# Attention with a two-stage post-norm feed-forward: residual sums ahead of the relus, and the last two tiles normalised and read in parts

### Which function is being tuned?

```python
# x: (8, 2048, 1024); Wq, Wk, Wv: 1024 x 1024; biases left out here
def attn(x):
    logits = einsum('bik,bjk->bij', x @ Wq, x @ Wk)       # causal: j > i is -inf
    probs = softmax(logits, axis=1) / sqrt(1024)           # over the queries i
    return x + einsum('bij,bjv->biv', probs, x @ Wv)
def ffn(x):                                                # M = 64, INNER = 16
    h = relu((x @ Win + bin_)[..., None] * W1 + b1)
    return (einsum('btmh,mh->btm', h, W2) + b2) @ Wout + bout
x = layernorm(x + attn(x))
x = layernorm(x + ffn(x))
```

### What does the change do?

- Steps 0 to 11: VectorE calls `resid` ahead of `vrelu`.
- Steps 12 to 15: `norm2` stands ahead of `sev` instead of behind `smax`; `ffn_t` goes one or two matmuls later into the second half of the read.
- Tile 14: `resid` in two halves with batch-norm statistics (`resid_part`, `moments`, `root`), as tile 15 had it.
- Tile 15: read in parts of 512, 384 and 128 columns, the last into the bank that `ffn_o(15)` uses later; `ffn_o(13)`, `ffn_t(14)`, `ffn_g(14)` and `ffn_o(14)` stand between matmuls of that read.
- The second normalisation of tiles 12 and 13 goes from VectorE to ScalarE, as tile 14's was already.

```diff
-TQ = {12: 0, 13: 0, 14: 0, 15: 2, 16: 5}
+TQ = {12: 0, 13: 1, 14: 2, 15: 2}
...
+        def at(it, c):
+            return BASE[SLOT["o", 15]] if c == 896 else BASE[SLOT["r", it]] + c
...
             def read_v(it, vt, lo, hi):
...
-                    into(k, (vY, it + 1))
+                    into(k, (vY, it + 1) if it < 14 else (vRh, 2))
...
-                if it == 15 and vt == 0 and hi == 16:
+                if it >= 14 and vt == 0 and hi == it + 1:
                     ins.then_inc(pRh, 1)
+
+            def read_c(it, c, w, lo, hi):
+                b = at(it, c)
+                for jc in range(lo, hi):
+                    o = COFF[jc] + (it - jc) * 128
+                    ins = t.matmul(ps[:, b:b + w], P[:, o:o + 128],
+                                   V[:, jc * VS + c:jc * VS + c + w],
+                                   start=(jc == 0), stop=(jc == it))
+                if hi == it + 1:
+                    ins.then_inc(pRh if c + w < D else pR, 1)
...
-            for s in range(LATE, NT + 1):
+            for s in range(LATE, NT):
...
+            read_v(15, 0, 0, 7)
+            ffn_o(13)
+            read_v(15, 0, 7, 12)
+            ffn_t(14)
+            read_v(15, 0, 12, 16)
+            read_c(15, 512, 384, 0, 9)
+            ffn_g(14)
+            read_c(15, 512, 384, 9, 16)
             ffn_o(14)
+            read_c(15, 896, 128, 0, 16)
+            read_s(15)
             ffn_t(15)
             ffn_g_last(15)
             ffn_o(15)
...
             def sev(it):
-                v.wait_ge(aRs, it + 1)
+                if it < 14:
+                    v.wait_ge(aRs, it + 1)
+                else:
+                    v.wait_ge(aRt, it - 13)
...
-            def resid_half(it, h):
-                if h == 0:
+            def resid_part(it, n, c, w):
+                if n == 0:
                     v.wait_ge(sXs[it % NXS], 16 * (it // NXS + 1))
-                    v.wait_ge(pRh, 1)
+                if c + w < D:
+                    v.wait_ge(pRh, it - 13 + n)
                 else:
                     v.wait_ge(pR, it + 1)
-                v.scalar_tensor_tensor(half(xsl(it), h), half(xsl(it), h), 2.0,
-                                       half(pair(SLOT["r", it]), h),
+                m = 2 * (it - 14) + n
+                v.scalar_tensor_tensor(xsl(it)[:, c:c + w], xsl(it)[:, c:c + w], 2.0,
+                                       ps[:, at(it, c):at(it, c) + w],
                                        ALU.mult, ALU.add).then_inc(vRh, 1)
-                v.wait_ge(vRh, h + 1)
-                v.bn_stats(bst[:, 0, 6 * h:6 * h + 6], half(xsl(it), h)).then_inc(vBn, 1)
+                v.wait_ge(vRh, m + 1)
+                v.bn_stats(bst[:, it - 14, 6 * n:6 * n + 6],
+                           xsl(it)[:, c:c + w]).then_inc(vBn, 1)
...
             for s in range(LATE):
+                if s >= 2:
+                    resid(s - 2)
                 if s >= 3:
                     vrelu(s - 3)
-                if s >= 2:
-                    resid(s - 2)
                 if s >= 4:
                     zpre(s - 4)
...
-            for s in range(LATE, NT + 1):
+            for s in range(LATE, NT):
                 resid(s - 2)
                 zpre(s - 3)
+                norm2(s - 4)
                 sev(s - 2)
                 vrelu(s - 2)
-                if s < NT:
-                    smax(s, 0)
-                norm2(s - 4)
-                if s < NT:
+                smax(s, 0)
+                if s < 15:
                     gev(s - 2)
                     scale(s)
-            resid_half(15, 0)
-            resid_half(15, 1)
-            moments(0)
+            resid_part(14, 0, 0, 512)
+            resid_part(14, 1, 512, 512)
+            moments(0, 2, 2)
+            gev(13)
+            scale(15)
+            sev(14)
+            zpre(13)
+            vrelu(14)
+            resid_part(15, 0, 0, 512)
             gev(14)
+            resid_part(15, 1, 512, 384)
+            resid_part(15, 2, 896, 128)
+            moments(1, 3, 5)
             sev(15)
             vrelu(15)
             zsum(14)
             gev(15)
             zmean(14)
-            norm2(13)
             zpre_half(15, 0)
             zpre_half(15, 1)
-            moments(1)
+            moments(2, 2, 7)
             norm2_half(15, 0)
             norm2_half(15, 1)
...
-            def root(it, n, sLn, sRs):
+            def root(n, col):
                 a.wait_ge(vMv, n + 1)
...
+            def norm2(it):
+                j = it - 12
+                a.wait_ge(aRs2, it + 1)
+                a.activation(nb2[:, j:j + 1], nmean[:, 16 + it:17 + it], AF.Identity,
+                             scale=rstd[:, 16 + it:17 + it]).then_inc(aNb, 1)
+                a.wait_ge(aNb, j + 1)
+                a.activation(xsl(it), xsl(it), AF.Identity, bias=nb2[:, j:j + 1],
+                             scale=rstd[:, 16 + it:17 + it]).then_inc(aZ, 1)
...
                 stat2(s - 3)
-            stat1(14)
+            root(0, 14)
+            norm2(12)
             relu(14)
             stat2(13)
-            root(15, 0, aLn, aRs)
+            norm2(13)
+            root(1, 15)
             relu(15)
             stat2(14)
...
+            norm2(14)
+            root(2, 31)
```

More of the change, by code:

```diff
@@ L187, in build_nc @@
     pRh, pOh, vBn, vMv = sem("pRh"), sem("pOh"), sem("vBn"), sem("vMv")
-    vRh, vZh, aNb, aZ = sem("vRh"), sem("vZh"), sem("aNb"), sem("aZ")
+    vRh, vZh, aRl, aRt, aNb, aZ = sem("vRh"), sem("vZh"), sem("aRl"), sem("aRt"), sem("aNb"), sem("aZ")
     vBr, pBv, aBv = sem("vBr"), sem("pBv"), sem("aBv")
@@ L501, in build_nc @@
         w2d = sbr("w2d", [128, 8 * 128], BF16)
-        bst = sbr("bst", [128, 2, 12], F32)
-        mv = sbr("mv", [128, 2, 2], F32)
-        nb2 = sbr("nb2", [128, 1], F32)
+        bst = sbr("bst", [128, 3, 18], F32)
+        mv = sbr("mv", [128, 3, 2], F32)
+        nb2 = sbr("nb2", [128, 3], F32)
+        def at(it, c):
+            return BASE[SLOT["o", 15]] if c == 896 else BASE[SLOT["r", it]] + c
         def xsl(it):
@@ L667, in _ @@
                 read_v(s - 1, 0, 2, s)
-                if s < NT:
-                    score(s, 0)
+                score(s, 0)
                 tq = TQ[s]
@@ L807, in zpre_half, with moments @@
                 v.wait_ge(vZh, h + 1)
[L808 to L812, removed]
+                v.bn_stats(bst[:, 2, 6 * h:6 * h + 6], half(xsl(it), h)).then_inc(vBn, 1)
+            def moments(n, parts, done):
+                v.wait_ge(vBn, done)
+                v.bn_aggr(mv[:, n, :], bst[:, n, 0:6 * parts]).then_inc(vMv, 1)
             def norm2_half(it, h):
-                v.wait_ge(aRs2, it + 1)
-                v.tensor_scalar(half(xsl(it), h), half(xsl(it), h), mv[:, 1, 0:1],
+                v.wait_ge(aRt, 3)
+                v.tensor_scalar(half(xsl(it), h), half(xsl(it), h), mv[:, 2, 0:1],
                                 rstd[:, 16 + it:17 + it], ALU.subtract, ALU.mult).then_inc(vZ, 1)
@@ L916, in stat2 @@
                              scale=-0.5).then_inc(aRs2, 1)
-            def root(it, n, sLn, sRs):
+            def root(n, col):
                 a.wait_ge(vMv, n + 1)
[L920 to L925, removed]
+                a.activation(lnv[:, col:col + 1], mv[:, n, 1:2], AF.Ln,
+                             bias=eps[:, 0:1], scale=1.0).then_inc(aRl, 1)
+                a.wait_ge(aRl, n + 1)
+                a.activation(rstd[:, col:col + 1], lnv[:, col:col + 1], AF.Exp,
+                             scale=-0.5).then_inc(aRt, 1)
+            def norm2(it):
[6 more added lines that the diff above has]
+                             scale=rstd[:, 16 + it:17 + it]).then_inc(aZ, 1)
             def relu(it):
@@ L979, in _ @@
                     for h in range(2):
-                        s.wait_ge(vZ, it + h)
+                        s.wait_ge(vZ, it - 2 + h)
                         s.dma_start(out=z_h[it * 128:(it + 1) * 128, h * 512:(h + 1) * 512],
@@ L983, in _ @@
                     break
-                if it == NT - 2:
-                    s.wait_ge(aZ, 1)
+                if it >= NT - 4:
+                    s.wait_ge(aZ, it - 11)
                 else:
```

### What does the profiler show before the change?

The page is one execution under the profiler, slowest core; times in us unless marked ns, Lnnn a source line. Parts: engine busy times, 40 slices in busy tenths (PEclk is TensorE's granted clock), DMA queues, the critical chain, the costliest instruction groups (busy, mean ns, idle before and its releaser), DMA issues.

```text
span 322.9 us, 5891 instructions; the slowest of 8 cores (318.4 to 322.9 us)
## 1 busy us (share of the span) xinstructions
PE 301.3 (93%) x2053; PEld 150.5 (47%) x2053; DVE 155.8 (48%) x372; ACT 152.8 (47%) x329; POOL 18.7 (6%) x35
## 2 busy tenths in 40 slices
PE   2789999999999999999999999999999999999950
PEld 0134444444457446445454555554554555555430
DVE  1243333343010003446657866855655676666775
ACT  3367000000422230634767687577556676766554
POOL 0005960000000000000000000000000000000000
PEclk9978999999999989999999999999999999999985
DMA  7999999999600692000000321320331231110114
GB/s 159 294 354 275 145 160 176 159 151 169 104 2 2 165 298 93 0 0 2 1 2 0 131 72 61 132 98 33 132 97 75 92 130 61 66 38 37 66 67 195
DMA packets 16254, 34.67 MB, mean 107 GB/s; under 512 B 2465, under 2 KB 4513, under 8 KB 16226
## 3 DMA queue, kind: packets, MB, share of 16 engines
q1 hardware_dynamic: 10016, 25.44, 23.6%
q0 software_dynamic: 6208, 8.86, 18.9%
q10 hardware_dynamic: 2, 0.00, 0.0%
HBM read 34.76 MB, written 8.39 MB: 134 GB/s over the span
## 4 chain that ended last, share of the span: by engine, by line
PE 87%; DVE 4%; DMA 3%; issue 2%; SPq 2%; ACT 1%; DVEq 0%; ACTq 0%
PE ps L541 17%; PE ps L235 17%; PE ps L585 17%; PE ps L557 13%; PE ps L278 9%; PE ps L358 5%; DMA P_sb<-xt 3%; PE ps L605 2%; PE ps L615 2%; PE ps L371 1%; SPq L476 1%; PE ps L569 1%; PE ps L573 1%; DVE xs_sb L736 1%; SPq L478 1%
## 5 line engine op out<-in xcount | busy, mean ns | idle before, releaser
L235 PE MATMUL ps<-wv_sb,xT_sb 128*128 128x512 bf16 x256 | 61.3, 402 | 4.3 <-DVE xT_sb L390 3.2
L585 PE MATMUL ps<-V_sb,P_sb 128*128 128x512 bf16 x272 | 64.6, 379 | 0.0
L541 PE MATMUL ps<-xT_sb,Kp_sb 128*128 128x512 bf16 (+3 forms) x320 | 62.1, 347 | 0.0
L235 PEld LDWEIGHTS ps<-wv_sb,xT_sb 128*128 128x128 bf16 x256 | 25.4, 101 | 40.6 <-issue 17.3
L557 PE MATMUL ps<-xT_sb,B_sb 128*128 128x512 bf16 x192 | 43.4, 379 | 0.4 <-DVE xs_sb L736 0.3
L541 PEld LDWEIGHTS ps<-xT_sb,Kp_sb 128*128 128x128 bf16 x320 | 29.2, 98 | 27.4 <-issue 0.7
L932 ACT ACTIVATE HT_sb<-ps,b1x_sb,w1c_sb 128x128 bf16<-128x128 f32 x80 | 29.8, 463 | 22.4 <-PE ps L599 22.4
L585 PEld LDWEIGHTS ps<-V_sb,P_sb 128*128 128x128 bf16 x272 | 25.5, 98 | 27.2
L467 ACT ACTIVATE B_sb<-ps 128x1024 bf16<-128x1024 f32 x8 | 7.9, 1028 | 62.8 <-PE ps L278 62.8
L396 DVE TENSOR_TENSOR V_sb<-ps,bvb_sb 128x512 bf16<-128x512 f32 x32 | 19.9, 684 | 33.9 <-PE ps L235 33.9
L885 ACT ACTIVATE P_sb<-ps,eb_sb 128x1024 bf16<-128x1024 f32 (+7 forms) x24 | 20.8, 865 | 19.1 <-DVE eb_sb L702 19.0
(11 more groups left out here) (110 smaller groups left out, 247.7 us busy)
## 6 DMA issues: line engine op xcount, KB each, us to landing
xs_sb<-x SPq DMA_DIRECT2D x16, 512.0 KB, 4.8
z<-xs_sb SPq DMA_DIRECT2D x15, 512.0 KB, 2.7
Kp_sb<-wv SPq DMA_DIRECT2D x16, 256.0 KB, 9.1
P_sb<-xt SPq DMA_DIRECT2D x16, 256.0 KB, 9.6
xT_sb<-xt POOLq DMA_DIRECT2D x8, 256.0 KB, 12.3
wkT_sb<-wkT POOLq DMA_DIRECT2D x8, 256.0 KB, 23.6
wqT_sb<-wqT POOLq DMA_DIRECT2D x8, 256.0 KB, 24.7
P_sb<-wvT POOLq DMA_DIRECT2D x1, 2048.0 KB, 44.4
```

The source lines that it names most:

```text
L235: return t.matmul(ps[:, k * 1024 + vt * 512:k * 1024 + vt * 512 + 512], xT[:, kc * T + tt * 128:kc * T + tt * 128 + 128], wv[:, kc * D + v ...
L541: ins = t.matmul(ps[:, BASE[k] + s0:BASE[k] + s0 + sw], Kp[:, kc * T + jc * 128:kc * T + jc * 128 + 128], xT[:, kc * T + i0 + s0:kc * T + ...
L585: ins = t.matmul(ps[:, k * 1024 + vt * 512:k * 1024 + vt * 512 + 512], P[:, o:o + 128], V[:, jc * VS + vt * 512:jc * VS + vt * 512 + 512], ...
```

### How fast was the old version?

| what | value |
|---|---|
| median of 3 runs (lowest, highest) | 321.47 us (321.42, 323.07) |
| the profiled execution, its time | 324.47 us |
| its span, slowest core (all cores) | 322.9 us (318.4 to 322.9) |
| mean granted clock of that core | 0.968 |
| TensorE (PE) busy | 301.3 us, 93% |
| VectorE (DVE) busy | 155.8 us, 48% |
| ScalarE (ACT) busy | 152.8 us, 47% |
| PE busy from 120 to 300 us | 179.4 of 180 us |
| PE busy from 300 to 323 us | 11.6 of 23 us, granted clock 0.75 |
| one `norm2` of a tile on DVE (L821), mean | 0.81 us |

### Did it help?

Change in run time: -0.32%.

The kernel after takes 320.79 us (median of 22 runs, 319.83 at the lowest), the kernel before 321.43 us (median of as many): a ratio of 0.9968, interval 0.9954 to 0.9982. It is faster by 0.32%, 1.03 us (0.58 to 1.48); the two medians by themselves differ by 0.64 us (0.20%). The ratio compares fast runs alone: one run of the kernel after fell into a slow state (377.71 us).

A forecast was written before the change was run, and what follows sets the result against it. TensorE was taken to bound the kernel up to about 308 us, then the last tile's chain of single operations. Gains of 0.8 us from the tail and 0.1 to 0.3 from the steps ahead gave 320.5 us, range 319.4 to 321.6.

The forecast's parts named there:

- within 0.5%: Whole kernel: the time after lies within 0.5% of the time before; chance 0.68, against 0.22 faster and 0.10 slower.
- the tail: Last tile's chain of single operations, behind about 308 us: `sev(15)` near 309.7 us, 0.8 us earlier, the rest unchanged.
- rows 1 show little: TensorE's listed waits ahead of 308 us: one wait for a residual sum, 0.3 us; steps ahead gain 0.1 to 0.3.
- The tail's sum: Last read to `sev(15)`: read ends some 0.9 us later, near 307.8; less VectorE work behind it; `sev(15)` 0.8 us earlier.
- The narrow last part: Tile 15's last 128 columns: sum and statistics, a quarter microsecond each, replace two halves of 0.68 + 0.69 us each.
- The strongest way to a slower kernel: `norm2` ahead of `sev` costs 0.8 us in four steps; without idle time TensorE stalls some 0.6 us a step: 323 us.
- A term put at nothing: Tiles 12 and 13 moved to ScalarE: frees VectorE time that was not on the last stretch; no gain counted.

### Why the time came out as predicted, with another sum

**The time.** 320.5 us was predicted, within 319.4 to 321.6, and 320.79 measured. The direction, the size (1.0 us forecast; 1.03 measured by the ratio, 0.64 by the medians) and the verdict "within 0.5%" held. The sum behind them did not: it put 0.8 us into the tail and 0.1 to 0.3 ahead of it, and the traces show 0.5 and 1.16. So the near hit is luck: one term was too high by 0.3 us, the other too low by about 0.9, and of the 1.66 us that they make together the time shows 1.03 at best estimate.

**The main cause.** Most of the gain is the order of calls ahead of the last read. In steps 7 and 11 VectorE had waited 0.66 and 2.10 us for `ffn_t` before it made the residual sum that frees TensorE's next PSUM buffer; in step 14 `ffn_t` had stood where TensorE waited for `sev`. With only `resid` put ahead of `vrelu` the way from the first to the last diagonal mask fell from 168.56 to 167.90 us; with only the order of steps 12 to 15 to 168.10; with both to 167.40, which is all that the whole change reaches there. The kernel with both orders and the old tail has a time ratio of 0.9946 (0.9912 to 0.9979), the whole change 0.9968 (0.9954 to 0.9982).

**The step that failed: "rows 1 show little".** The prediction took TensorE's listed wait for a residual sum, 0.3 us, as all that lay ahead of the tail. The step with that wait was 0.44 us longer, and two more waits of 0.07 and 0.23 us idle, which the prediction did not count, cost 0.23 and 0.40. Idle time on TensorE is counted from the end of a matmul's record, and a record goes 0.16 us beyond the point at which the next matmul can start (512 columns: 0.38 us long, one every 0.216 us; 128 columns: 0.22 us long, one every 0.056), so each wait is about 0.16 us longer than its row.

**The tail's sum.** The mechanism was right, a later read but less work of VectorE behind it; the terms were off. With tile 14's `ffn_g` and `ffn_o` inside it, the read was to end 0.9 us later; measured from the last mask it ended 1.1 later, with delays of 0.18 and 0.10 us in front of `ffn_o(13)` and `ffn_g(14)` in it. From the read's end to `sev(15)` 1.9 us were forecast in place of 3.6; it took 2.06 in place of 3.58. So `sev(15)` came 0.40 us earlier, not 0.8; from there to the end of the span the length stayed, as forecast (12.76 and 12.75 us). The narrow last part, which carried the argument, is worth 0.2 to 0.3 us: with the second half of the read uncut the way from the last mask to `sev(15)` is 15.70 us in place of 15.49; the sum and statistics take 0.8 us more, but the read ends 0.57 us earlier. What the rest of the tail's 0.5 us owes to each of its other parts was not tried.

**The risk that was the condition.** The strongest way to a slower kernel was to be `norm2` ahead of `sev`, at up to 0.6 us a step. It cost nothing: in steps 13 to 15 `sev` started no later against the mask, and in step 12, where it came 0.35 us later, nothing waited for it. Its old place would have been the loss. With `norm2` behind `smax` and all else as after, the tail took 24.92 us in place of 24.20, because 0.81 us of it delayed tile 14's residual, then `gev(13)`, then `ffn_o(13)` inside the read by 0.69 us. With both orders undone the new tail was 0.19 us longer than the old, and the time ratio 1.0022 (0.9992 to 1.0052).

**A term put at nothing.** Moving the second normalisation of tiles 12 and 13 to ScalarE was to free VectorE time that was not on the last stretch. For tile 13 the trace before agrees: its `norm2` ended at 315.01 us, and VectorE then idled 0.17 us. For tile 12 it does not: its `norm2` (305.69 us, 0.80 long) stood in an almost unbroken run of VectorE from 304.73 to 309.27, directly ahead of tile 15's two sums, the second of which began 0.88 us after the read had ended. It was not tried by itself, so how much of the 0.5 us is its share stays open.

**What stays open.** From the first mask to the last normalisation each core gained 1.66 us, the time 0.58 to 1.48. From the last normalisation to the end the mean went from 3.95 to 4.04 us. In one profile each, the four kernels with the new tail have 4.04 to 4.25 there and the four with the old one 3.75 to 4.13, too close to call; whether the last stores give back part of the tail's gain is not settled.

### What carries over to other kernels?

On an engine that executes in the order of its list, put first the call whose input is ready and which frees a buffer for the busiest engine; a call that waits for that engine's latest work goes behind it. Price waits of a 93% busy TensorE by the distance between two marks that every step has, before against after, not by the idle column. Work inserted into the last read pays only when what it needs is ready by then: look at the engine that makes the input, one step ahead.

### What did the runs show of the hardware?

- At a granted clock of 1.00, idle time of TensorE in the profile understated each of three waits by 0.16 us: 0.07, 0.28 and 0.23 us idle were 0.23, 0.44 and 0.40 us of time.
- Sixteen matmuls of 128 columns, each with its own weight load, ran one every 56 ns (16 in 0.90 us, from 303.41 to 304.31), those of 384 columns one every 163 ns. So cutting a read of 512 columns into 384 and 128 cost TensorE next to nothing: 219 ns a pair in place of 216.
- On VectorE a cut costs more: a sum out of PSUM took 0.68 us for 512 columns, 0.56 for 384 and 0.29 for 128, and so did the statistics (0.69, 0.56, 0.29): 0.85 us for the two parts in place of 0.68.
